# Decoder layer: the last batch's cross-attention queries made between the first row maxima, and another order of loads and stores round the stage border

**Profiler page.** The page is one execution under the profiler, slowest core; times in us unless marked ns, Lnnn a source line. Parts: engine busy times, 40 slices in busy tenths (PEclk is TensorE's granted clock), DMA queues, the critical chain, the costliest instruction groups (busy, mean ns, idle before and its releaser), DMA issues. The chain is left out here.

```text
span 1002.1 us, 22455 instructions
## 1 busy us (share of the span) xinstructions
PE 911.4 (91%) x8720; PEld 452.7 (45%) x8728; DVE 805.9 (80%) x1740; ACT 585.3 (58%) x681; POOL 190.6 (19%) x289
## 2 busy tenths in 40 slices
PE   1848999999389999999999999999999997999998
PEld 1424555555113333333333333333333325888887
DVE  7964878786399999999999999999999924755554
ACT  2414444445006777878878878788788795422221
POOL 8546344455500000000000000000000003200000
PEclk9979999999659999999999999999999996999999
DMA  5371877778832323242323232323233100000000
GB/s 164 126 201 31 240 239 260 251 244 262 246 123 84 59 49 74 48 76 48 75 48 75 58 65 58 65 59 65 57 65 66 18 3 1 1 12 1 10 10 10
DMA packets 60282, 91.37 MB, mean 91 GB/s; under 512 B 8865, under 2 KB 45217, under 8 KB 59801
## 3 DMA queue, kind: packets, MB, share of 16 engines
q1 hardware_dynamic: 60184, 90.04, 34.9%
HBM read 50.46 MB, written 37.98 MB: 88 GB/s over the span
## 5 line engine op out<-in xcount | busy, mean ns | idle before, releaser
L1371 ACT ACTIVATE x_probs<-S 128x1024 f32<-128x1024 f32 (+1 forms) x416 | 423.7, 1026 | 146.8 <-PE S L1298 135.6
L1408 DVE TENSOR_REDUCE x_pmax<-ring 128x1 f32<-128x512 f32 x768 | 476.3, 682 | 24.5 <-PE ring L1245 23.3
L1274 PE MATMUL U<-x_probs,x_v 128*9 128x256 f32 (+1 forms) x3328 | 258.4, 382 | 2.6 <-ACT x_u L1362 0.4
L1245 PE MATMUL ring<-x_k,x_q 51*128 51x512 bf16 x768 | 204.7, 394 | 18.5 <-PEq L752 9.6
L1298 PE MATMUL S<-x_q,x_k 54*128 54x256 bf16 (+1 forms) x1664 | 164.9, 276 | 0.6 <-ACT x_probs L1371 0.4
L1298 PEld LDWEIGHTS S<-x_q,x_k 54*128 54x128 bf16 (+1 forms) x1664 | 49.0, 96 | 159.8 <-issue 114.5
L1245 PEld LDWEIGHTS ring<-x_k,x_q 51*128 51x128 bf16 x768 | 63.9, 94 | 86.4 <-DVE x_pmax L1408 55.0
L1385 POOL TENSOR_TENSOR x_mparts<-x_nmax,x_zero 128x8 bf16<-128x8 f32 x32 | 6.4, 200 | 504.3 <-DVE x_nmax L1418 504.3
L956 ACT ACTIVATE s_probs<-S 128x1024 f32<-128x1024 f32 x64 | 51.7, 811 | 83.4 <-PE S L882 82.3
L1630 ACT ACTIVATE e_silu<-S 128x512 f32<-128x512 f32 x64 | 38.3, 599 | 100.6 <-PE S L1565 100.6
L1274 PEld LDWEIGHTS U<-x_probs,x_v 128*9 128x9 f32 (+1 forms) x3328 | 50.3, 88 | 101.5 <-issue 75.3
(11 more groups left out here) (179 smaller groups left out, 954.1 us busy)
## 6 DMA issues: line engine op xcount, KB each, us to landing
scr_ks<-c_k SPq DMA_DIRECT2D x48, 400.2 KB, 7.4
x_k<-scr_ks SPq DMA_DIRECT2D x64, 300.2 KB
scr_v<-c_v SPq DMA_DIRECT2D x8, 936.0 KB, 9.3
x_v<-scr_v SPq DMA_DIRECT2D x32, 234.0 KB, 4.8
c_ctx<-in_ctxT SPq DMA_DIRECT2D x8, 800.5 KB, 6.1
e_wd<-scr_ks_self SPq DMA_DIRECT2D x8, 384.0 KB, 4.6
scr_qs<-xn SPq DMA_DIRECT2D x48, 64.0 KB, 4.1
x_q<-scr_qs SPq DMA_DIRECT2D x64, 48.0 KB
```

The source lines that it names most:

```text
L1245: pe.matmul(ring[r][:], qb[g][rows, j, qt * P:(qt + 1) * P], kb[g][rows, j, RW * c:RW * (c + 1)], start=True, stop=True)\
L1274: mm = pe.matmul(U[32 * t:32 * t + VW, 0:T], vv[g][0:m, kt, t, :], probs[0:m, (g * KT + kt) % 4, par, j * T:(j + 1) * T], start=(kt == 0), ...
L1371: act.activation(probs[0:m, u % 4, :, :], S[0:m, u % 2, :, :], ACT.Exp)\
L1408: dve.tensor_reduce(pmax[i][:, par, TT * j + qt, c:c + 1], ring[r][:], AX.X, ALU.max).then_inc(drained, 1)
```

**Old kernel.**

| what | value |
|---|---|
| median of 3 runs | 1005.9 us (1002.69 to 1009.15) |
| the profiled execution's own time | 1003.86 us |
| its span | 1002.1 us |
| PE, DVE, ACT, POOL busy | 91%, 80%, 58%, 19% |
| granted TensorE clock, mean | 0.959 |
| stretch 256 to 262 us: clock, DMA share, rate | 0.74, 1.04, 179 GB/s |
| stretch 268 to 274.5 us: PE, DVE, ACT busy; clock; rate | 0.00, 0.00, 0.00 us; 0.50; 280 GB/s |
| stretch 280 to 286 us: PE, DVE busy; clock; DMA share | 6.00, 6.00 us; 0.50; 0.14 |
| stretch 299 to 303 us, and 303 to 307 us: clock | 0.50, 0.97 |

**Computes.**

```python
x = x + _L0_attn_ref(_layernorm(x), WQ_w, WQ_b, WK_w, WK_b, WV_w, WV_b, Wo_w, Wo_b)
x = x + _L0_xattn_ref(_layernorm(x), ctx_1024, ctx_1024, fside_BxS2_0, wq, bq, wk, bk, wv, bv, wo, bo)
x = x + _L0_ffn_ref(_layernorm(x), gate_w, w_gate, w_up, w_down)

def _L0_xattn_ref(query, key, value, weights, wq, bq, wk, bk, wv, bv, wo, bo):
    Q = _split_heads(query @ wq + bq)
    K = _split_heads(key @ wk + bk)
    V = _split_heads(value @ wv + bv)
    scores = jnp.einsum('bhqd,bhkd->bhqk', Q, K) / np.sqrt(D_K)
    log_w = jnp.log(weights + 1e-20)[:, None, None, :]
    attn = jax.nn.softmax(scores + log_w, axis=-1)
    out = jnp.einsum('bhqk,bhkd->bhqd', attn, V)
    B, H, S, Dk = out.shape
    return out.transpose(0, 2, 1, 3).reshape(B, S, D_MODEL) @ wo + bo
```

**Change tried.** The queries of the last batch (7) leave the end of the self-attention stage. They are made in the first part of cross-attention: statistics before the first row maximum, the norm behind number 7, the transposes (TensorE) behind the scores of number 10 and the copy behind maximum 11, the projection behind scores 14, and the scaling behind maximum 15, in the bank U instead of the ring. SyncE's order changes too: ahead of the border it loads groups 0 and 1 instead of all four, and stores batches up to 5; groups 2 and 3, the queries of batches 6 and 7 and the context of batch 7 move behind it, the last behind the first maxima rows.

```diff
--- before.py
+++ after.py
@@ -119,7 +119,8 @@
             sp.wait_ge(ready[K_PART[r]], b + 1)
             sp.dma_start(scr["ks"][one, :, r, :, :].rearrange("o e n k -> (o e) n k"),
                          self.kp[i][K_PART[r] - 1][:]).then_inc(self.stored[i], 16)
-        sp.wait_ge(drained, values_drained)
+        if drained is not None:
+            sp.wait_ge(drained, values_drained)
         sp.dma_start(scr["v"][one].rearrange("o p v -> (o p) v"),
                      self.vb[i][:].rearrange("p g t v -> p (g t v)")).then_inc(self.stored[i], 16)
 
@@ -788,9 +789,8 @@
                         sp.wait_ge(context.stored[0], 2 * 16 * context.STORES)
                         sp.wait_ge(context.stored_log, 16 * MP)
                         sp.wait_ge(q_stored, 16 * NPROD * (B - 4))
-                        for g in range(2):
-                            load_cross_keys(sp, scr, next_stacks, 0, g)
-                            load_cross_queries(sp, scr, next_stacks, 0, g)
+                        load_cross_keys(sp, scr, next_stacks, 0, 0)
+                        load_cross_queries(sp, scr, next_stacks, 0, 0)
                     if not first:
                         context.store(sp, scr, b - 1, 1 - s, drained, base(b, False))
                     if b >= 3:
@@ -798,21 +798,17 @@
                     if isinstance(b, int) and b == 1:
                         context.store_log(sp, scr)
                     if last:
-                        for g in range(2, G):
-                            load_cross_keys(sp, scr, next_stacks, 0, g)
-                            load_cross_queries(sp, scr, next_stacks, 0, g)
+                        load_cross_keys(sp, scr, next_stacks, 0, 1)
+                        load_cross_queries(sp, scr, next_stacks, 0, 1)
                     n = base(b, first)
                     for u in range(SU):
                         for kind, a in self_ring(u, first, last):
                             if kind == "maxima":
                                 maxima_rows(n, 1 - s)
                             n = n + 1
-                    if last:
-                        queries.store(sp, scr, q_stored, B - 3)
 
                 over_pairs(batch)
-                context.store(sp, scr, B - 1, 1, drained, AFTER)
-                queries.store(sp, scr, q_stored, B - 2)
+                queries.store(sp, scr, q_stored, B - 3)
 
             @block.tensor
             def _(pe):
@@ -933,10 +929,6 @@
                 n = AFTER + 1
                 tensor_turn(pe, filled, drained, n, AFTER, range(TT), ring[n % 3], y, ident)
                 tensor_output(pe, filled, drained, n + 1, n, range(TT), ring[(n + 1) % 3], yT, wo)
-                pe.wait_ge(drained, n)
-                queries.tensor_turn(pe, ring[(n + 2) % 3], B - 1, ident).then_inc(filled, 1)
-                pe.wait_ge(drained, n + 1)
-                queries.tensor_project(pe, drained, n + 2, ring[(n + 3) % 3]).then_inc(filled, 1)
 
             @block.scalar
             def _(act):
@@ -1013,9 +1005,6 @@
 
                 over_pairs(batch)
                 queries.pool_split(pool, drained, AFTER, q_stored, B - 2)
-                queries.pool_root(pool, B - 1)
-                queries.pool_split(pool, drained, AFTER + 4, q_stored, B - 1)
-                queries.pool_bias(pool, x, B - 1)
 
             @block.vector
             def _(dve):
@@ -1087,13 +1076,6 @@
                 n = AFTER + 1
                 vector_turn(dve, filled, drained, n, range(TT), ring[n % 3], yT)
                 vector_output(dve, filled, drained, n + 1, range(TT), ring[(n + 1) % 3], x, B - 1)
-                dve.wait_ge(drained, n + 2)
-                queries.vector_stats(dve, x, B - 1)
-                queries.vector_norm(dve, x, B - 1)
-                dve.wait_ge(filled, n + 3)
-                queries.vector_turned(dve, ring[(n + 2) % 3]).then_inc(drained, 1)
-                dve.wait_ge(filled, n + 4)
-                queries.vector_whole(dve, ring[(n + 3) % 3], B - 1).then_inc(drained, 1)
 
 
 
@@ -1168,6 +1150,8 @@
         (w_in, set_up, filled, drained, maxed, scored, exped, valued, evac, normed, msplit) = sems(
             nc, ctx, "x_w_in x_set_up x_ring_filled x_ring_drained x_maxed x_scored x_exped x_valued "
                      "x_evac x_normed x_msplit")
+        q_turned, q_copied, q_projected, q_whole = sems(
+            nc, ctx, "x_q_turned x_q_copied x_q_projected x_q_whole")
         m_in = sems(nc, ctx, "x_max_in0 x_max_in1 x_max_in2 x_max_in3")
         values_in = sems(nc, ctx, "x_values_in0 x_values_in1 x_values_in2 x_values_in3")
         load_in = stacks.loaded
@@ -1207,11 +1191,17 @@
                         sp.dma_start(qb[g][row:row + MP, :, :].rearrange("p j q -> p (j q)"),
                                      mrows[MC * par:MC * (par + 1), :]).then_inc(m_in[g], 16)
 
-                for g in range(G):
-                    load_values(0, g)
-                queries.store(sp, scr, stacks.stored[0], B - 1)
+                load_values(0, 0)
+                for g in range(2, G):
+                    load_values(0, g - 1)
+                    load_cross_keys(sp, scr, stacks, 0, g)
+                    load_cross_queries(sp, scr, stacks, 0, g)
+                load_values(0, G - 1)
                 sp.dma_start(wo[:], io["xwo"]).then_inc(w_in, 16)
+                for c in (B - 2, B - 1):
+                    queries.store(sp, scr, stacks.stored[0], c)
                 maxima_rows(XA, 0)
+                context.store(sp, scr, B - 1, 1, None, None)
                 experts.load(sp, io)
                 for i in range(2):
                     sp.wait_ge(context.stored[i], 16 * context.STORES * (B // 2 + 1))
@@ -1279,6 +1269,10 @@
                 pe.wait_ge(load_in[0], 16 * NL)
                 for a in range(XA):
                     scores_rows(a, a % 3, 0, a, a >= 3)
+                    if a == 10:
+                        queries.tensor_turn(pe, U, B - 1, ident).then_inc(q_turned, 1)
+                    if a == 14:
+                        queries.tensor_project(pe, q_copied, 0, U).then_inc(q_projected, 1)
                 turn_maxima(XA, XA % 3, 1)
                 pe.wait_ge(load_in[1], 16 * NL)
                 for a in cross_early():
@@ -1393,6 +1387,9 @@
                         .then_inc(msplit, 1)
 
                 pool.memset(zero[:], 0.0).then_inc(set_up, 1)
+                queries.pool_root(pool, B - 1)
+                queries.pool_split(pool, q_whole, 0, stacks.stored[0], B - 1)
+                queries.pool_bias(pool, x, B - 1)
                 pool.wait_ge(set_up, 1)
                 split(0)
                 split(1)
@@ -1424,8 +1421,17 @@
                     dve.tensor_copy(mrows[:], ring[r][:].bitcast(BF16)[0:2 * MC, 0:P])\
                        .then_inc(drained, 1)
 
+                queries.vector_stats(dve, x, B - 1)
                 for a in range(XA):
                     row_max(a, a % 3, a, 0)
+                    if a == 7:
+                        queries.vector_norm(dve, x, B - 1)
+                    if a == 11:
+                        dve.wait_ge(q_turned, 1)
+                        queries.vector_turned(dve, U).then_inc(q_copied, 1)
+                    if a == 15:
+                        dve.wait_ge(q_projected, 1)
+                        queries.vector_whole(dve, U, B - 1).then_inc(q_whole, 1)
                 group_max(XA, 0)
                 maxima_out(XA, XA % 3, 0, None)
                 for a in cross_early():
```

**Forecast.** SyncE's serial issue was taken to bound the border; new border 261.45 plus 21.3 to the first column scores plus 2.6 added starts the loop at 285.4, 10.5 us earlier, giving 995.5 us, range 990 to 1001.

**Outcome.** Change in run time: -1.2%.

The changed kernel takes 993.38 us (median of 4 runs, 992.61 to 994.43) against 1005.56 us before (4 runs, 1002.69 to 1009.15): ratio 0.9875, 95% interval 0.9853 to 0.9897. That is 12.2 us less by the medians. The profiled executions differ by 10.1 us in span (1002.1 and 992.0 us) and by 10.1 us in their own times (1003.86 and 993.78 us).

The account below looks back on a forecast made before the run.

Parts of the forecast that it names:

- SyncE's backlog: Border of self- and cross-attention: SyncE, issuing transfers one after another until 273.91 us, holds the next stage until 274.56.
- two query stores: SyncE's queue ahead of the border: two query stores leave it, batch 7's being taken as the one ending at 273.91.
- The new border: Start of cross-attention: batch 6's split on GpSimd ends the old stage, next starts at 261.45 us, 13.1 us earlier.
- the change of stage: Between the old stage's last work and cross-attention's start: 0.65 us, as after SyncE's last store before.
- The work added behind it: Start of cross-attention, up to the loop: 2.3 us of added work and stalls, with 0.3 for late landing 2.6.
- 1.5 of VectorE's operations: First 26 row maxima, paced by VectorE: norm (0.60), copy (0.43) and scale (0.48) add 1.5 us.
- 0.3 of statistics: Start of cross-attention: statistics fall mostly into VectorE's wait for the first scores, adding only 0.3 us.
- 0.5 of stalls: First row maxima: TensorE's transposes and projection sit between scores and may cost 0.5 us in stalls.
- 0.3 of a late landing: Before the maxima rows: SyncE finishes issuing batch 7's query store about when the maxima are ready; 0.3 us allowed.
- Nothing is given back later: After the cross-attention loop's start: nothing behind it gives back the 10.5 us gain.
- the slow clock remain: Start of the cross-attention loop: TensorE's slow clock was expected to remain there; no size given.
- The strongest way to the other side: Behind the maxima rows: context stores and 3 MB expert weights delay second group's maxima rows 12 us; time 1008.

**Why the prediction was right, and which of its terms were off.**

**The main cause.** The kernel got faster because cross-attention starts 12.95 us sooner, at the price of 1.83 us of work added at its start. The border, where cross-attention's first instruction starts, followed the later of two things: SyncE's last issue, at 273.91 us, and, hidden behind it, GpSimd's work on the last batch's queries, at 269.33. The change takes both away, and the border moves from 274.56 to 261.61 us. Neither half does it. With SyncE's new order alone the border fell to 269.81, where GpSimd's work ends, and the kernel took 1001.22 us. With the queries moved alone GpSimd was done at 261.74, but SyncE only at 274.70, the border was still at 275.35 and the kernel took 1006.38 us. Both together took 993.54, beside 1004.37 of the kernel before on the same chip. By the medians the parts sum to 3.15 - 2.01 = 1.1 us of gain, the whole is 10.8. That is the mark of two waits in parallel.

**The queue was read rightly, the batch was not.** The prediction said that SyncE's backlog held the border. With the queries moved alone the border came 0.65 us behind SyncE's last issue (274.70), though GpSimd had been done since 261.74. With only batch 7's context store put back ahead of the border of the changed kernel, its issue took SyncE 7.2 us, the border came 4.79 us later, and the kernel took 4.5 us more. But it called the last store before the border that of batch 7 and let two query stores leave; it was batch 6's, and one store left. Batch 7's was issued behind the border before as well (276.37). The sum did not hang on it, since the new border was taken from GpSimd's split and not from what SyncE no longer did.

**The new border.** Forecast 261.45 from the split of batch 6 at 260.80 and 0.65 us for the change of stage; measured 261.61. Two errors cancelled: the split ended 0.5 us later (261.30), and the change of stage took 0.31 us. The agreement within 0.2 us is luck to that extent. The 0.65 us was read where SyncE is last.

**The work added behind it.** Forecast 2.6 us: 1.5 of VectorE's operations, 0.3 of statistics, 0.5 of stalls, 0.3 of a late landing. Measured 1.83 us (from the border to the first exponential 24.13 less 22.30; the four traces with the moved queries have 24.12 or 24.13). Its parts: the first row maximum starts 0.93 us into the stage instead of 0.65, which is the 0.28 of the statistics; from there to the group's maxima it is 16.71 us instead of 15.15, so 1.56, of which 0.59, 0.41 and 0.48 are norm, copy and scaling. Two terms were mis-sized. The stalls of 0.5 came to 0.08 net, with one visible wait of VectorE for TensorE, 0.27 us: the transposes and the projection went between scores that VectorE had not yet reduced. And the late landing of 0.3 came to nothing: from the issue of the maxima rows to the first exponential it is 4.50 us, and was 4.51. The store of batch 7's queries was expected to be issued at about the moment the maxima were ready; its split ended 15.3 us into the stage, and the issue was over 0.56 us before that of the maxima rows.

**Nothing is given back later: wrong by 1 us.** This step of the forecast failed. The first exponential comes 11.12 us earlier, the end of the span only 10.1. The windows of the two kernels (us; busy time and instructions of PE, PEld, DVE, ACT, POOL; granted clock as a share of 2.4 GHz; mean busy share of the 16 transfer engines; GB/s) show where it goes. First the changed one, then the one before:

```profile
256.00:262.00 6.00, 2.14 (x13) 1.09 (x11) 1.93 (x7) 0.00 (x0) 5.17 (x7) 1.00 0.22 56
262.00:268.00 6.00, 4.98 (x12) 0.84 (x9) 5.86 (x15) 0.00 (x0) 0.89 (x2) 0.55 0.89 210
...
290.00:295.00 5.00, 5.00 (x36) 1.19 (x32) 3.68 (x6) 2.05 (x2) 0.00 (x0) 0.50 0.92 318
295.00:299.00 4.00, 3.91 (x41) 1.28 (x37) 3.41 (x8) 2.32 (x3) 0.00 (x0) 0.79 0.91 352
299.00:303.00 4.00, 3.57 (x31) 1.02 (x30) 4.00 (x8) 2.50 (x3) 0.80 (x4) 1.00 0.98 416
```

```profile
256.00:262.00 6.00, 1.29 (x7) 0.72 (x6) 2.65 (x10) 0.00 (x0) 5.42 (x8) 0.74 1.04 179
...
295.00:299.00 4.00, 4.00 (x16) 1.15 (x15) 4.00 (x8) 1.36 (x2) 0.00 (x0) 0.50 0.77 244
299.00:303.00 4.00, 4.00 (x25) 0.79 (x24) 3.16 (x6) 1.71 (x2) 0.00 (x0) 0.50 1.01 428
303.00:307.00 4.00, 3.75 (x39) 1.14 (x35) 3.95 (x8) 2.05 (x2) 0.00 (x0) 0.97 0.30 121
```

The clock falls to 0.50 near the border in both, and comes back in the stretch 295 to 299 us here, in 303 to 307 there. That is some 7 us earlier where the loop starts 11 us earlier, so more of the loop runs at 1.2 GHz. The first and the sixth exponential are 11.51 us apart (285.74 to 297.25) where they were 10.28 (296.86 to 307.14); the sixth ones, first changed, then before:

```profile
297.25 1.02 ACT L1365 ACTIVATE x_probs<-S 128x1024 f32<-128x1024 f32 x1 [1.07 <-PE S L1292]
```

```profile
307.14 1.02 ACT L1371 ACTIVATE x_probs<-S 128x1024 f32<-128x1024 f32 x1 [0.92 <-PE S L1298]
```

The forecast had the slow clock remain, but not that it would cover more of the loop. The other traces show the same link. By an estimate from the stretch in which the level changes, the clock was back 6.4 us after the first exponential in the kernel before, 6.3 with SyncE's order alone, 6.6 with the queries moved alone and 6.5 with the context store put back, and the first and sixth exponentials were 10.28, 10.28, 10.36 and 10.34 us apart. In the repeat of the changed kernel it was back after 9.3 us and they were 10.72 apart, in the changed kernel after 10.9 us, and they were 11.51 apart. So the changed kernel lost 1.2 us in one execution and 0.4 in the other. What keeps the clock low for longer there is open. The rows show 0.50 and 1.00, and values between only in stretches within which the level changes. The Trainium skill, "TensorE: Matmul & The Clock Gate", section "What's actually happening", states two levels, 1.2 and 2.4 GHz, with the low one as the default that activity lifts. The rows agree as far as they go: 0.50 and 1.00 of 2.4 GHz are these two levels.

**The strongest way to the other side did not happen.** It was that 3.4 MB of context stores and the expert weights, issued behind the maxima rows, would hold up the second group's maxima rows by 12 us. Those rows were issued at 308.29, against 318.41 before: 10.1 us earlier, not later. The transfers had a share of 0.91 to 1.01 from 286 to 303 us and were over by 303 to 307 (0.04).

**The time.** Forecast 995.5, measured 993.38. The mechanism was right, and its size close: 10.5 us forecast, 10.1 us between the traces, 10.8 by the medians of a second comparison, both kernels side by side on one chip. In part that is luck. The loop's first column scores came at 284.78, 0.6 us before the forecast 285.4, as the added work was put too high by 0.8, and the slow clock then took about 1 us back. The larger part of the 2.1 us between forecast and time is the level of the kernel before: the forecast took it as 1005.9, and in that comparison (22 runs of it) its median is 1004.37, with a spread over 6.8 us.

**What to carry to other kernels.**

In all six traces (the kernel before, the changed one and its repeat, and the three between them) the next stage began 0.31 to 0.65 us after the last of the engines was done, and the one that only issues transfers counts among them. So list when each engine is done, not only the last: here the second was 4.6 us ahead of the last, and either half of the change alone looked like a small gain (3.2 us) or like nothing. Transfers that the next stage's first work does not need are candidates to be issued behind the border.

Where the small work stands matters as well. With SyncE's new order, the last batch's queries at the end of the stage held the border for 8.2 us (269.81 against 261.61), as a chain in which each engine waits for another. Between the row maxima, where other work fills those waits, the same queries cost 1.83 us.

**What the runs showed of the hardware that was not expected.**

The issue of six query stores (64.0 KB each) is not of one length. In the six traces it took SyncE 5.55 to 8.57 us in all 32 places where it came directly behind a context store of 3.4 MB, as at 267.92 us of the kernel before (5.99), and 3.73 to 3.75 us in the eight places where it stood alone behind something else, as at 276.37 us of the same kernel (3.75). The share of the transfer engines doesn't explain it: it was 0.92 over that short issue (276.4 to 280.1 us) and 0.84 over the long one (267.9 to 273.9). What in the store ahead lengthens it was not tried. The Trainium skill, "Perfetto Trace Analysis", section "Per-engine timelines", says of such an instruction that its profiled time runs from its semaphores being there to the sequencer being free, and leaves out the movement of the data. The rows agree: in the changed kernel the issue of the first maxima rows ends at 282.81, and the scores that need their data begin at 284.78.

The change of stage took 0.31 us where GpSimd was last (in the changed kernel, in its repeat, and with SyncE's order alone). Where SyncE was last it took 0.65 us before, 0.65 with the queries moved alone and 0.41 with the context store put back. What makes SyncE's longer was not examined.
